# Step inputs in PSUM, half of the state sums on GpSimd, the step projection kept by ScalarE

**Trace summary.** How to read it: one execution, slowest core, us unless ns; L and a number is a source line. 1 busy time by engine, 2 the same in 40 slices (tenths; PEclk the granted TensorE clock), 3 DMA queues, 4 the chain that set the end, 5 groups by cost and what they waited for, 6 DMA issues and landing times. The chain is left out here.

```text
span 864.2 us, 14211 instructions
## 1 busy us (share of the span) xinstructions
PE 774.3 (90%) x5104; PEld 660.5 (76%) x5104; DVE 642.3 (74%) x740; ACT 570.4 (66%) x1483; POOL 350.5 (41%) x132
## 2 busy tenths in 40 slices
PE   5879799999999999999998569696999999986996
PEld 5869699799798897997995446594988888864553
DVE  4359999999999999999999997511444434466893
ACT  2569979879879779789598773265433323248783
POOL 0018578587587696695784885000000000000000
PEclk9989899999999999999999899998999999998998
DMA  8510201102002002002003500495101100000100
GB/s 287 175 63 1 97 1 37 72 2 86 22 0 86 21 0 86 21 0 98 9 30 129 188 1 21 106 357 137 32 23 41 46 36 37 1 1 1 32 22 32
DMA packets 17692, 52.64 MB, mean 61 GB/s; under 512 B 2434, under 2 KB 3458, under 8 KB 16116
## 3 DMA queue, kind: packets, MB, share of 16 engines
q1 hardware_dynamic: 17652, 52.11, 17.9%
HBM read 48.32 MB, written 3.78 MB: 60 GB/s over the span
## 5 line engine op out<-in xcount | busy, mean ns | idle before, releaser
L998 POOL TENSOR_TENSOR h<-h,bc 128x896 f32<-128x896 f32 x126 | 349.8, 2778 | 191.7 <-DVE h L1371 126.9
L1090 ACT ACTIVATE dA<-dt,a_neg 128x111 f32<-128x111 f32 x1024 | 292.8, 376 | 44.9 <-DVE h L1371 27.7
L1371 DVE TENSOR_TENSOR_SCAN h<-dA,u 128x896 f32<-128x896 f32 x128 | 257.5, 2012 | 7.2 <-ACT dA L1090 7.0
L1208 PE MATMUL yb<-h,ident 128*128 128x224 f32 x1016 | 217.7, 364 | 34.7 <-POOL h L998 33.9
L1208 PEld LDWEIGHTS yb<-h,ident 128*128 128x128 f32 x1016 | 189.8, 194 | 55.3 <-POOL h L998 36.0
L1362 DVE TENSOR_TENSOR u<-dtx,bc 128x896 f32<-128x896 f32 x128 | 142.5, 1114 | 6.9 <-PE pre L1145 2.5
L1152 PE MATMUL pre<-hT,w_in 128*128 (+1 forms) x1024 | 119.8, 277 | 0.9 <-ACT hT L1027 0.6
L1152 PEld LDWEIGHTS pre<-hT,w_in 128*128 128x128 f32 x1024 | 119.5, 194 | 1.3 <-ACT hT L1027 0.8
L1169 PE MATMUL pre<-hid,diag 128*128 128x112 f32 x512 | 59.3, 275 | 0.0
L1169 PEld LDWEIGHTS pre<-hid,diag 128*128 128x128 f32 x512 | 59.2, 192 | 0.0
L1220 PE MATMUL pre<-w_out,ym 128*112 128x512 f32 x128 | 58.3, 598 | 0.0
(11 more groups left out here) (167 smaller groups left out, 914.9 us busy)
## 6 DMA issues: line engine op xcount, KB each, us to landing
bc<-bc_dram SPq DMA_DIRECT2D x8, 1792.0 KB, 6.5
raw<-in_L_ffn_w_dram SPq DMA_DIRECT2D x2, 4096.0 KB, 30.3
w_in<-in_L_attn_W_in_dram SPq DMA_DIRECT2D x8, 512.0 KB, 8.1
hT<-in_ctx_dram SPq DMA_DIRECT2D x4, 750.0 KB
kv<-in_ctx_dram SPq DMA_DIRECT2D x4, 750.0 KB
w_out<-in_L_attn_W_out_dram SPq DMA_DIRECT2D x1, 2048.0 KB
x<-in_x_dram SPq DMA_DIRECT2D x8, 224.0 KB, 2.5
x_dram<-x SPq DMA_DIRECT2D x8, 224.0 KB, 2.3
```

Source lines behind the costliest of these rows:

```text
L998: i = nc.gpsimd.tensor_tensor(states, states, of_states(bc[p], 1, k), ALU.mult)
L1090: i = nc.scalar.activation(dA[:, k % RA, (c * NU + n) * L + 1:(c * NU + n + 1) * L], dt[p][:, ct, 1:L], ACT.Exp, scale=a_neg[:, ct, state: ...
L1208: i = nc.tensor.matmul(yb[g % 2][:, 0:NC * L].rearrange("p (c t) -> p c t", c=NC), ident[:, :], h[:, k % RH, :, n, :], start=(q == 0 and n ...
L1371: nc.vector.tensor_tensor_scan(states, dA[:, k % RA, :], u[:, k % RU, 0:NC * NU * L], 0.0, ALU.mult, ALU.add).then_inc(scan_done, 1)
```

**Timings so far.**

| | us |
|---|---|
| time, median of 3 runs | 864.27 |
| time of the profiled execution | 866.07 |
| its span in the profile | 864.2 |
| TensorE busy | 774.3 |
| VectorE busy | 642.3 |
| ScalarE busy | 570.4 |
| GpSimd busy | 350.5 |
| GpSimd multiplies h by C, 126 of 128x896 | 349.8 busy, 2778 ns each |
| VectorE scans, 128 | 257.5 busy, 2012 ns each |
| TensorE state sums, 1016 instructions | 217.7 busy |
| ScalarE moves mixed channels to z, 64 of 128x112 | 17.0 busy |
| ScalarE's rstd of batches 1 to 7 (two table loads, two activations) | 39.46 to 42.58 of the span |

**Reference program.**

```python
proj = layernorm(x) @ W_in + b_in
hidden, gate = jnp.split(proj, 2, axis=-1)
conv_out = silu(causal_depthwise_conv(hidden, conv_w, conv_b))
dt_in, Bm, Cm = jnp.split(conv_out @ W_x, [128, 128 + 16], axis=-1)
delta = softplus(dt_in @ W_dt + b_dt)
A = -jnp.exp(a_log)
# for each time t:  h = exp(delta_t * A) * h + (delta_t * conv_t) * B_t
#                   y_t = sum over the 16 states of h * C_t
y = (y + conv_out * d_param) * silu(gate)
x = x + y @ W_out + b_out
```

**Patch.** It touches the first block alone:

- the product delta * conv (dtx) was one 128x896 product a batch into SBUF, at its own slot; it is now made in four parts of 128x224, each just ahead of the first of four units, into the rest of the PSUM banks that hold u, so that the product into u reads one operand from PSUM;
- in 12 of the 16 units GpSimd, after its multiply, adds states 0 and 1 to states 2 and 3 (128x448), and TensorE then adds up two terms and not four;
- the step projection's result goes to z with its bias by eight ScalarE activations of 128x112, where VectorE had two adds of 128x448;
- b_out is added to the block's input x by GpSimd ahead of the pipeline (x + b_out, stored to DRAM for batches 1 to 7 and read back at the residual); the bias matmul of the output projection goes;
- GpSimd's waits for the part products, the slots of z, of exp and ln, and the last two lags follow suit; softplus comes ahead of a slot's input.

The skip term (conv times d_param into yb) stays with VectorE.

```diff
@@ -23,17 +23,17 @@
-LAGS = (2, 3, 4, 4, 5, 8)
+LAGS = (2, 3, 4, 4, 6, 9)
...
-    z=12, parts=14, lost=15, res=15, last_res=11, sp=1, dtx=2,
-
-    kh=2, raw=5, silu=8, kx=10, el=13, ln=15,
-
-    halved=(),
+    z=12, parts=14, lost=15, res=15, last_res=11, sp=1,
+
+    kh=2, raw=5, silu=8, kx=10, el=12, ln=15,
+
+    halved=(0, 1, 2, 3, 4, 5, 6, 7, 8, 11, 13, 15),
...
@@ -812,8 +813,6 @@
             hid_bias = sb("hid_bias", [P, CT, 1])
-            bout = sb("bout", [1, DM])
-            ones_row = sb("ones_row", [1, L])
             stats = sb("stats", [L, B, 6])
@@ -827,7 +826,6 @@
             dt = [sb(f"dt{p}", [P, CT, L]) for p in range(2)]
-            dtx = sb("dtx", [P, CT, L])
             bc = [sb(f"bc{p}", [P, 2, N, L]) for p in range(2)]
@@ -838,14 +836,19 @@
+            bout = y[0][0:L, :, :].rearrange("p c t -> p (c t)")[:, 0:DM]
+            moved = bc[1][0:L, :, :, :].rearrange("p a n t -> p (a n t)")[:, 0:(B - 1) * DM].rearrange("p (b d) -> p b d", b=B - 1)
+
             pre0, pre1 = bank("pre0"), bank("pre1")
...
             u = ctx.enter_context(nc.psum_tensor("u", [P, RU, 1024], F32))
+            dtx = u[:, :, NC * NU * L:(NC * NU + 1) * L]
...
             cleared = sem("cleared")
+            bout_loaded, moved_ready, moved_stored = sem("bout_loaded"), sem("moved_ready"), sem("moved_stored")
             stats_seen = sem("stats_seen")
@@ -916,6 +919,7 @@
                     sp.dma_start(rows[:, 0, :], x[0]).then_inc(x_in, 16)
+                    sp.dma_start(bout, b_out.partition_broadcast(L)).then_inc(bout_loaded, 16)
...
@@ -966,11 +969,14 @@
                             sp.dma_start(x1_dram[b - 1], x1[:, :]).then_inc(x1_stored, 16)
-                        if this:
+                        if this and not (isinstance(b, int) and b == 0):
                             due(sp, x1_stored, left)
-                            sp.dma_start(x1[:, :], x[b]).then_inc(xr_in, 16)
+                            sp.dma_start(x1[:, :], xb_dram[b]).then_inc(xr_in, 16)
                     spread(0, 0)
+                    sp.wait_ge(moved_ready, B)
+                    sp.dma_start(xb_dram[1:B].rearrange("b t d -> t b d"), moved).then_inc(moved_stored, 16)
+                    sp.wait_ge(moved_stored, 16)
                     run(sp, period)
@@ -982,13 +988,21 @@
+                    def moved_inputs(b):
+
+                        dst = x1[:, :] if b == 0 else moved[:, b - 1, :]
+                        nc.gpsimd.tensor_tensor(dst, rows[:, b, :], bout, ALU.add).then_inc(moved_ready, 1)
+
                     def after_shared(b, k):
...
                             return
-                        for slot, done in (("parts", sum_done), ("lost", lost_ready), ("sp", dt_ready), ("dtx", dtx_ready)):
+                        for slot, done in (("parts", sum_done), ("lost", lost_ready), ("sp", dt_ready)):
                             if k == (at[slot] - C_LAG - 1) % UNITS:
                                 pool.wait_ge(done, b + 2)
+                        if (k + C_LAG + 1 - INPUT_LAG) % UPC == 0:
+                            ahead = k + C_LAG + 1 - INPUT_LAG
+                            pool.wait_ge(dtx_ready, GROUPS * b + ahead // UPC + 1)
@@ -998,7 +1012,7 @@
                             i.then_inc(prod_done, 1)
-                            pool.wait_ge(prod_done, len(HALVED) * b + HALVED.index(k) + 1)
+                            pool.wait_ge(prod_done, len(HALVED) * b + sum(not taken(b, i) for i in HALVED if i < k) + 1)
                             i = nc.gpsimd.tensor_tensor(states[:, :, 0:NU // 2, :], states[:, :, 0:NU // 2, :],
@@ -1009,6 +1023,12 @@
+                    pool.wait_ge(bout_loaded, 16)
+                    pool.wait_ge(x_in, 16)
+                    moved_inputs(0)
+                    pool.wait_ge(rest_in, 16)
+                    for b in range(1, B):
+                        moved_inputs(b)
                     run(pool, period)
@@ -1064,13 +1084,24 @@
+                    def keep_z(b):
+
+                        act.wait_ge(conv_ready, b + 1)
+                        for half in range(2):
+                            act.wait_ge(z_psum, 2 * b + half + 1)
+                            for c in range(4):
+                                ct = 4 * half + c
+                                i = nc.scalar.activation(z[:, ct, :], (pre0, pre1)[half][:, c * L:(c + 1) * L],
+                                                         ACT.Identity, bias=vec[:, ct, BDT:BDT + 1])
+                            i.then_inc(z_ready, 1)
+
                     def exp_of(b, p):
...
                         act.wait_ge(exp_done, b + 1)
-                        due(act, dtx_ready, b - 1)
+                        due(act, dtx_ready, GROUPS * (b - 1))
                         due(act, dA_ready, UNITS * (b - 1))
@@ -1109,12 +1140,14 @@
                                     keep_xp(b + 1)
+                                if s == at["z"]:
+                                    keep_z(b + 1)
                                 if s == at["el"]:
...
-                    act.wait_ge(cleared, 3)
+                    act.wait_ge(cleared, 2)
                     rstd_of(0, 1, 1)
@@ -1127,6 +1160,7 @@
                     keep_xp(0)
+                    keep_z(0)
                     rstd_of(1, B - 1, 2)
@@ -1213,12 +1247,11 @@
                             pe.wait_ge(x1_ready, b + 1)
-                            nc.tensor.matmul(pre0[0:L, :], ones_row[:, :], bout[:, :], start=True, stop=False)
                         for c in range(4 * half, 4 * half + 4):
...
                             i = nc.tensor.matmul(pre0[0:L, :], y[p][:, c, :], w_out[:, c, :],
-                                                 start=False, stop=(c == CT - 1))
+                                                 start=(c == 0), stop=(c == CT - 1))
                         i.then_inc(out_psum, 1)
...
@@ -1290,16 +1323,15 @@
                     pe.wait_ge(hT_ready, B)
-                    pe.wait_ge(w_out_loaded, 32)
+                    pe.wait_ge(w_out_loaded, 16)
                     run(pe, period)
...
                     nc.vector.memset(eps_c[:, :], LN_EPS).then_inc(cleared, 1)
-                    nc.vector.memset(ones_row[:, :], 1.0).then_inc(cleared, 1)
                     nc.vector.memset(dA[:, :, :], 0.0).then_inc(cleared, 1)
-                    dve.wait_ge(cleared, 3)
+                    dve.wait_ge(cleared, 2)
@@ -1313,16 +1345,9 @@
                         for b in range(first, first + n):
+                            dve.wait_ge(moved_ready, b + 1)
                             nc.vector.tensor_scalar(rows[:, b, :], rows[:, b, :], mv[:, b, 0:1], rstd[:, b:b + 1],
                                                     ALU.subtract, ALU.mult).then_inc(hn_ready, 1)
-
-                    def keep_z(b):
-
-                        for half in range(2):
-                            dve.wait_ge(z_psum, 2 * b + half + 1)
-                            bias = vec[:, 4 * half:4 * half + 4, BDT:BDT + 1].broadcast_to([P, 4, L])
-                            nc.vector.tensor_tensor(z[:, 4 * half:4 * half + 4, :], quad((pre0, pre1)[half], None),
-                                                    bias, ALU.add).then_inc(z_ready, 1)
@@ -1343,24 +1368,28 @@
-                    def step_inputs(b, p):
-                        dve.wait_ge(dt_ready, b + 1)
-                        dve.wait_ge(conv_ready, b + 1)
-                        due(dve, u_done, UNITS * b)
-                        nc.vector.tensor_tensor(dtx[:, :, :], dt[p][:, :, :], conv[p][:, :, :], ALU.mult)\
+                    def step_inputs(b, p, g):
+
+                        if g == 0:
+                            dve.wait_ge(dt_ready, b + 1)
+                            dve.wait_ge(conv_ready, b + 1)
+                        due(dve, u_done, UNITS * b + UPC * g)
+                        cts = slice(NC * g, NC * (g + 1))
+                        nc.vector.tensor_tensor(dtx, dt[p][:, cts, :], conv[p][:, cts, :], ALU.mult)\
                             .then_inc(dtx_ready, 1)
...
-                        ct = NC * (k // UPC)
+                        if k % UPC == 0:
+                            step_inputs(b, p, k // UPC)
+                            dve.wait_ge(dtx_ready, GROUPS * b + k // UPC + 1)
                         if k == 0:
                             dve.wait_ge(bc_ready, 16 * b + 16)
-                            dve.wait_ge(dtx_ready, b + 1)
                             if isinstance(b, int) and b == 0:
...
                         nc.vector.tensor_tensor(u[:, k % RU, 0:NC * NU * L].rearrange("p (c n t) -> p c n t", c=NC, n=NU),
-                                                dtx[:, ct:ct + NC, :].unsqueeze(2).broadcast_to([P, NC, NU, L]),
+                                                dtx.unsqueeze(2).broadcast_to([P, NC, NU, L]),
                                                 of_states(bc[p], 0, k), ALU.mult).then_inc(u_done, 1)
@@ -1399,29 +1428,26 @@
```

(18 more changed lines are left out.)

**After the run.** The edit saved 1.0% of the run time.

The changed kernel takes 856.6 us (median of 8 runs, 853.1 to 861.6) where the kernel before takes 865.6 us (median of 8): ratio 0.990, 95% interval 0.987 to 0.993, so about 9 us faster. The profiled execution has a span of 854.7 us (864.2 before). The forecast was faster and 848 us; the time lies inside the range of 838 to 859 us, but the gain is about half of the one forecast.

A forecast was written before the change was run, and what follows sets the result against it. The prediction took TensorE and VectorE both to be at their limit in the steady pipeline. From 864.3 us it took 16 us over seven periods and 4 in the last, added 3.5 ahead of the pipeline: 848 us, range 838 to 859.

The forecast's parts named there:

- TensorE and VectorE both were at their limit: In the pipeline's steady part before the change, TensorE is busy 59.0 us of 60 and VectorE 57.4, so both bind.
- four quarter products: On VectorE in each period, replacing the whole step-input product (about 1.0 us): four parts of about 0.43 us each.
- 48 us of work and 5 of waits: GpSimd per period: 16 x 2.08 us of multiplies, 12 x 1.2 of adds, 5 us waiting for shared products; under 56.4.
- The net gain of 2.3 us a period: VectorE in the pipeline loses keep_z, its wait and the whole step-input product, gains four parts: net 2.3 us a period.
- The wait for TensorE ahead of VectorE's moves to z: VectorE's wait ahead of keep_z, 3.5 us in 110 us or 1.85 us in each period of 58.7 us, goes.
- TensorE's relief of 11.0 us a period: TensorE in the pipeline loses 48 state instructions, 9.9 us a period, and the bias matmul, 1.1 us; it stops binding.
- Seven such periods: The pipeline's net 2.3 us a period was counted over seven periods, giving -16 us.
- The last period's gain of 4 us: In the last period the residual waits 4.92 us for TensorE; most of that goes, -4 us.
- The cost of 3.5 us ahead of the pipeline: Ahead of the pipeline ScalarE keeps z before making rstd (3.1 us), which puts exp_of later: +3.5 us.
- GpSimd's multiply falls to 2.08 us: In the pipeline, with step inputs in PSUM, each of GpSimd's 16 multiplies takes 2.08 us; beside two SBUF operands, 2.99.
- the 900 us that the prediction named for that case: If GpSimd still pays for the product into u (16 x 2.8 us): some 64 us a period; slower by over 0.5%: 0.07.

**Why the prediction was right in kind and wrong in size.**

The kernel became about 9 us faster (ratio 0.990, interval 0.987 to 0.993); 16 us were forecast (from 864.3 to 848 us). The main cause of the measured outcome: TensorE, busy 59.0 us of 60 before, was relieved, and VectorE's own stream now sets the period; and that stream was made longer by GpSimd's new adds, which stop VectorE's products of two SBUF operands. The number that shows it: with the same four adds placed in units 1, 5, 8 and 13 the steady period (one batch in the pipeline) is 58.52 us and the kernel takes 856.9 us, and in units 2, 6, 10 and 14, where no such product meets them, 57.32 us and 848.6 us.

- That TensorE and VectorE both were at their limit: right for TensorE, and VectorE was close behind. With z kept by ScalarE alone, which frees VectorE, the period stayed (60.65 to 60.62 us) and the kernel took 869.5 us: VectorE did not set that period. In the changed kernel TensorE is busy 54.0 us of 60 and VectorE 59.0.
- That four quarter products cost about 0.43 us each: this is the step that failed. It priced them as if nothing else ran. Undisturbed they take 0.38 us; in the changed kernel the mean is 0.70 us, because three of four arrive while an add of GpSimd runs (at 310.37 us the product meets the add that ends at 311.01 and ends 0.25 us later), and the softplus sum takes 1.37 for 1.08 us for the same reason. The forecast had counted the adds only as time on GpSimd, 48 us of work and 5 of waits, which fits in the period; those waits are the semaphores that hold GpSimd's multiply back until the product is done, but nothing holds back the add of the unit ahead. With eleven adds, all moved out of the way, the period fell from 58.91 to 57.32 us, all of it in these durations.
- The net gain of 2.3 us a period: 1.74 us was measured in the steady part. Two errors partly hide each other: without collisions the gain is 3.3 us. The wait for TensorE ahead of VectorE's moves to z was read rightly: 1.75 us a period went where 1.85 were counted, and 1 us a period of short gaps stayed. What was underrated is the work that VectorE loses: its busy time was forecast to fall by 0.5 us a period and falls by 1.75 us without collisions (58.10 to 56.35). Of that, the 16 products into u give 0.3 us, as they take 1.098 for 1.116 us, and the quarter products at 0.38 for 0.43 give 0.2. The period itself was taken as 58.7 us, by counting 30 scans in 110 us; it was 60.65.
- TensorE's relief of 11.0 us a period: its busy time fell by 7.2 us. The state sums fell by about 8.5 us where 9.9 were forecast, and the matmuls of the projection conv @ W_x grew by 2.2 us (their mean went from 0.267 to 0.367 us), as many ran at the lower of TensorE's two clocks. It cost nothing here, as TensorE has room left.
- Seven such periods: only six are steady. In the first one, while the pipeline fills, VectorE waits 7.1 us for ScalarE's decays (7.0 before), and it gained only 0.8 us. 7 x 2.3 = 16 us were forecast, 11.2 measured.
- The last period's gain of 4 us: 2.7 us. The wait of 4.92 us is gone and VectorE's idle time from the eighth batch's softplus to the last residual fell by 4.8 us, but its busy time grew by 2.1 us. Three of its part products are disturbed there (0.66 and twice 0.86 us), yet that does not explain the stretch: with the eleven adds moved none is disturbed, and it took 74.5 us against 73.8. Without any adds it took 71.4 us, with a granted TensorE clock of 1.00 where the changed kernel has 0.70. How much is the adds themselves and how much the clock stays open.
- The cost of 3.5 us ahead of the pipeline: right, 4.0 us were measured, and 3.6 us with z on ScalarE alone.
- That GpSimd's multiply falls to 2.08 us: right, 2.09 us. With the part products in SBUF it took 2.62 us, the add 1.60 and the kernel 907.6 us, near the 900 us that the prediction named for that case; but there too VectorE, busy 64.2 us of 65.1, set the period, where the prediction had put it down to GpSimd's own time. The PSUM placement carries the change.
- That the adds were needed to relieve TensorE was not questioned in the forecast. Without any add the period is 57.3 us at first and 57.93 us once TensorE is fully busy, and the kernel took 848.6 us: the other parts of the change (among them no bias matmul, and no waits for a slow multiply) had relieved it enough. As placed, the adds cost about 8 us net; placed aside they bring 0.3 us a period on average (57.64 to 57.32 us) and nothing that the kernel's time shows.

Left open: the bias matmul, the lags and the order of the slots were not tried one at a time, so how the 2.7 us between the period with z alone moved (60.62 us) and the one with everything but the adds (57.93 us) divide among them is argued from TensorE's busy and idle time, not shown. Nor is it known why the first period takes 59.5 us in the changed kernel and 61.2 to 62.7 us in the two kernels with their adds out of the way; it takes back 1.7 to 3.2 us of what the steady periods gain.

**What to carry to other kernels.**

When work moves to GpSimd, do not only add up its time: list the VectorE instructions with two SBUF operands and ask for each what GpSimd is executing when it arrives, also just ahead of an instruction that a semaphore holds back. Such a guard says nothing about the instruction that GpSimd still has ahead of it. And when several remedies for one full engine come in one change, measure the kernel without each: here it was about 8 us faster without the adds than with them.

**What the runs showed of the hardware.**

In these traces a VectorE product of two SBUF operands and a GpSimd operation on SBUF did not run side by side, and whichever started first finished first. VectorE waiting: 0.89 us for a part product of 0.38 us, ended 0.25 us after GpSimd's add. GpSimd waiting: a multiply of 2.07 us took 2.99 us when VectorE's product into u had started 0.05 us earlier, in the kernel before:

```profile
335.32 1.10 DVE L1362 TENSOR_TENSOR u<-dtx,bc 128x896 f32<-128x896 f32 x1
```

In both cases the loser ended 0.13 us earlier than if it had begun only when the winner was done (311.01 + 0.38 against 311.26 us, and 336.42 + 2.07 against 338.36 us). With one operand in PSUM neither waits: 1.098 us for the product and 2.09 us for the multiply, side by side.

The Trainium skill, page "SBUF — State Buffer", section "Who interferes with whom", says that a VectorE instruction with two SBUF inputs contends with a GpSimd instruction that reads SBUF, that one with at most one SBUF input outside the two-port modes does not, and that the order of issue decides who blocks, for the whole of the other's instruction. This case's traces agree in all three points, with the numbers above, but for the 0.13 us.

TensorE's granted clock fell in the steady part of the changed kernel: its mean is 0.96 over two steady periods, against 1.00 before and 1.00 without adds. Between 318 and 322 us it is 0.50, the lower of the two levels (1.2 GHz), after TensorE had waited 1.18 us for GpSimd's add and 2.32 us for ScalarE, with 1.0 us of work between. The projection's 32 matmuls take 6.41 us there; in the kernel before, at 1.00, they take 3.58 us:

```profile
318.00:322.00 4.00, 3.97 (x18) 3.79 (x19) 3.93 (x4) 3.97 (x12) 3.57 (x3) 0.50 0.00 0
```

```profile
318.03 6.41 PE L1216 MATMUL pre<-conv,w_x 128*128 128x112 f32 x32 [2.32 <-ACT gate L1076]
```

```profile
324.12 3.58 PE L1182 MATMUL pre<-conv,w_x 128*128 128x112 f32 x32
```

In the last period of the changed kernel (470 to 530 us) the mean clock was 0.68, against 0.91 before. In the steady part this costs nothing, as TensorE does not bind there; how much of the last stretch is due to it was not measured.
